# A four-layer transformer kernel: the load stage merged into linear attention, maxima pair by pair, early weights and statistics, score terms loaded between stores

### What is the reference?

```
x += linear_attention(layernorm(x))   # q,k,v = z W + b; per head (16 of 16 columns) 64 features exp(q F - max), same for k;
                                      # out = (q' (k'^T v)) / (q' sum k'), then a projection with bias
x += soft_mixture(layernorm(x))       # xn = LN(x)*gamma+beta; logits = (xn/|xn| * scale) @ (mu/|mu|), 256 slots (16 experts x 16)
                                      # dispatch = softmax over the experts, combine = softmax over the 256 slots
                                      # slots = dispatch^T xn; gelu(slots w1 + b1) w2 + b2; out = combine @ that
x += causal_attention(layernorm(x))   # q,k rotated by cos/sin of the position, 16 heads of 16 columns, softmax, output projection
x += top2_of_32_experts(layernorm(x))
```

### What does the change do?

- The stages "in" and "n1" and the first block of "la" are gone. In "la", SP loads batch 0 of x in four transfers, and DVE takes statistics as each lands, then a one-round root of 16 tiles. ACT issues mu, the weights, the biases, gamma, beta and the scale, squares mu and takes both roots. POOL clears the buffers, makes the identity and most of mu's norm; TensorE sums mu's squares in its `first`; DVE takes one reciprocal of mu's norm before `values(0)`. TensorE waits for all six weights at its third bank.
- In the last batch's slot 31 of "la", a two-round root of the 48 tiles of the first three batches is taken; the mixture's root at its head is gone. Instead a two-round root of the last 16 tiles follows the first batch's maxima.
- `maxima` is split: `column_maxima` takes a running maximum of two tiles at a time with `tensor_tensor`, `row_maxima_of` the row reductions of four tiles, with a semaphore of their own (`nrm_ready`). In batch 0 the row reductions move into `between(0..3)`.
- `XN` is one ring of 40 tiles; `normalise` waits for `ed_used` from pair 20 on.
- W, cos and sin of the projection are loaded by SP during the mixture (the angles once, for 16 tiles). In the last batch of the mixture, after the slot sums, the first 48 tiles' roots are taken in one round; those of the last 16 after quad 1 of the projection. "n3" is gone.
- In the projection the loops of DVE and ACT are written out. `load_terms` takes a list of its twelve transfers, and three of them are issued after each rotated store of `store(3)`. ACT writes the ones in four parts, at the end of each of the last four quads; the first of them waits for `ones_free`.
- `build` holds the projection's weights and the mixture's constants until after attention.

```diff
+            for k in range(4):
+                sp.dma_start(X[:, 4 * k:4 * k + 4, :], xv[0][:, 4 * k:4 * k + 4, :]).then_inc(first_in[k], 16)
+            sp.wait_ge(made, FM_ZERO)
+            for hl in range(8):
+                sp.dma_start(FM[hl * HD:(hl + 1) * HD, hl % 4 * M:(hl % 4 + 1) * M], io["pmT"]).then_inc(fm_sem, 16)
+            sp.wait_ge(fm_sem, 8 * 16)
+            sp.wait_ge(made, ZEROS)
...
+            for k in range(4):
+                dve.wait_ge(first_in[k], 16)
+                for t in range(4 * k, 4 * k + 4):
+                    v.bn_stats(st[:, t:t + 1, :], X[:, t:t + 1, :])
+            dve.drain()
+            newton_rstd(nc, dve, mean[:, 0:TPB], rstd[:, 0:TPB], st[:, 0:TPB, :], ln, ve_ready, root_ready, 0)
+            dve.drain()
...
+                dve.wait_ge(mu_rooted, 1)
+                v.reciprocal(tz, sq[:, 0, :]).then_inc(mu_inverted, 1)
+                dve.wait_ge(made, VX)
+                dve.wait_ge(w_sem, WEIGHTS)
...
+                    if not more and s == 2 * TPB - 1:
+                        done = slice(0, (B - 1) * TPB)
+                        newton_rstd(nc, dve, mean[:, done], rstd[:, done], st[:, done, :], ln, ve_ready, root_ready, B, 2)
...
+            act.dma_start(mu[:, :, :], io["mu"].rearrange("(c p) n -> p c n", p=P)).then_inc(mu_loaded, 16)
+            for dst, src in ((W[:, :, :], io["qkvT"].rearrange("(c p) n -> p c n", p=P)),
+                             (qb[:, :], io["qkv_b"][0:D].rearrange("(c p) -> p c", p=P)),
+                             (kb[:, :], io["qkv_b"][D:2 * D].rearrange("(c p) -> p c", p=P)),
+                             (vb[:, :], io["qkv_b"][2 * D:3 * D].partition_broadcast(P)),
+                             (pb[:, :], io["proj_b"].partition_broadcast(P)),
+                             (PW[:, :, :], io["projT"].rearrange("(c p) n -> p c n", p=P))):
+                with nc.allow_non_contiguous_dma(reason="a bias as columns, once"):
+                    act.dma_start(dst, src).then_inc(w_sem, 16)
...
+            act.wait_ge(mu_loaded, 16)
+            sc.activation(sq, mu[:, :, :], ACT.Square).then_inc(mu_squared, 1)
+            act.wait_ge(mu_summed, 1)
+            sc.activation(ty, R[3][:, 0:NS], ACT.Copy).then_inc(mu_copied, 1)
+            act.wait_ge(ve_ready, 1)
+            sc.activation(ln["t2"][:, 0:TPB], ln["ve"][:, 0:TPB], ACT.Sqrt).then_inc(root_ready, 1)
+            act.wait_ge(mu_kept, 1)
+            sc.activation(sq[:, 0, :], ty, ACT.Sqrt).then_inc(mu_rooted, 1)
+            act.wait_ge(w_sem, WEIGHTS)
+            act.wait_ge(rows_loaded, 48)
...
+                    if not more and s == 2 * TPB - 1:
+                        for r in range(2):
+                            act.wait_ge(ve_ready, B + r + 1)
+                            sc.activation(ln["t2"][:, :], ln["ve"][:, :], ACT.Sqrt).then_inc(root_ready, 1)
...
+            g.memset(FM[:, :], 0.0).then_inc(made, 1)
+            g.memset(ones[:, :], 1.0).then_inc(made, 1)
+            g.memset(ident[:, :], 0.0).then_inc(made, 1)
+            pool.wait_ge(made, IDENT - 1)
+            g.affine_select(out=ident[:, :], in_=ident[:, :], compare_op=ALU.not_equal, fill=1.0,
+                            base=0, pattern=[[-1, P]], channel_multiplier=1).then_inc(made, 1)
+            pool.wait_ge(made, IDENT)
+            g.tensor_copy(identb[:, :], ident[:, :]).then_inc(made, 1)
...
+            pool.wait_ge(mu_copied, 1)
+            g.tensor_scalar(ty, ty, 1e-24, None, ALU.max).then_inc(mu_kept, 1)
+            pool.wait_ge(mu_inverted, 1)
+            g.tensor_tensor(sq[:, 0, :], tz, tz, ALU.mult).then_inc(mu_step, 1)
...
+                        if b == 0 and n == 2:
+                            pe.wait_ge(w_sem, WEIGHTS)
...
+                pe.wait_ge(made, IDENT)
+                pe.wait_ge(mu_squared, 1)
+                for c in range(DC):
+                    last = mm(R[3][:, 0:NS], ones[:, :], sq[:, c, :], start=(c == 0), stop=(c == DC - 1))
+                last.then_inc(mu_summed, 1)
...
-    XN = [mem.sb(f"XN{u}", [P, TPB, D + 2]) for u in range(3)]
+    RING = 5 * TPB // 2
+    XN = mem.sb("XN", [P, RING, D + 2])
...
+            sp.wait_ge(loads, LOADED)
+            for c in range(3):
+                sp.dma_start(keep["W"][:, :, c * D:(c + 1) * D],
+                             io[("WqT", "WkT", "WvT")[c]].rearrange("(c p) n -> p c n", p=P)).then_inc(loads, 16)
+            for dst, src in ((keep["cos"], io["cos"]), (keep["sin"], io["sin"])):
+                sp.dma_start(dst[:, :, :], src.rearrange("(t p) j -> p t j", p=P)).then_inc(loads, 16)
+            sp.wait_ge(loads, LOADS)
...
+                if g >= RING // 2:
+                    ob, oi = (g - RING // 2) // PB, (g - RING // 2) % PB
+                    dve.wait_ge(ed_used, ob * QT + oi // 2 + 1)
...
-            def maxima(b, q):
+            def column_maxima(b, i):
+                dve.wait_ge(l_out, b * PB + i + 1)
+                if i == 1:
+                    v.tensor_tensor(cmq, L[b % 2][:, 0:2, :], L[b % 2][:, 2:4, :], ALU.max)
+                else:
+                    dve.drain()
+                    v.tensor_tensor(cmq, cmq, L[b % 2][:, 2 * i:2 * i + 2, :], ALU.max)
+                if i == PB - 1:
+                    dve.drain()
+                    v.tensor_tensor(cm[:, :], cmq[:, 0, :], cmq[:, 1, :], ALU.max).then_inc(cm_ready, 1)
+
+            def row_maxima_of(b, q):
                 dve.wait_ge(l_out, b * PB + 2 * q + 2)
-                v.tensor_reduce(cmq[:, q, :], L[b % 2][:, 4 * q:4 * q + 4, :].rearrange("p t n -> p n t"), AX, ALU.max)
-                v.tensor_reduce(nrm[b % 2][:, 4 * q:4 * q + 4], L[b % 2][:, 4 * q:4 * q + 4, :], AX, ALU.max, negate=True)
-                if q == QT - 1:
-                    dve.drain()
-                    v.tensor_reduce(cm[:, :], cmq[:, :, :].rearrange("p q n -> p n q"), AX, ALU.max).then_inc(cm_ready, 1)
+                v.tensor_reduce(nrm[b % 2][:, 4 * q:4 * q + 4], L[b % 2][:, 4 * q:4 * q + 4, :], AX, ALU.max, negate=True).then_inc(nrm_ready, 1)
...
-            newton_rstd(nc, dve, mean[:, :], rstd[:, :], st[:, :, :], ln, ve_ready, root_ready, 0, 2)
...
-            maxima(0, 0)
-            for g in range(PB + 1, EARLY):
-                normalise(g)
-            maxima(0, 1)
+            for k in range(1, 4):
+                normalise(PB + k)
+                column_maxima(0, 2 * k - 1)
+                column_maxima(0, 2 * k)
+            column_maxima(0, PB - 1)
             norm(part_of(1, 0))
-            maxima(0, 2)
-            maxima(0, 3)
+            late = slice(NT - TPB, NT)
+            newton_rstd(nc, dve, mean[:, late], rstd[:, late], st[:, late, :], ln, ve_ready, root_ready, 0, 2)
...
+                    if b == 0 and k < QT:
+                        row_maxima_of(0, k)
...
+                if b + 1 == B:
+                    done = slice(0, (B - 1) * TPB)
+                    newton_rstd(nc, dve, mean[:, done], rstd[:, done], st[:, done, :], {n: ln[n][:, done] for n in ln}, ve_ready, root_ready, NEWTONS, 1)
...
-                    maxima(b + 1, 0)
+                    for j in range(1, AHEAD):
+                        column_maxima(b + 1, j)
...
-                    for q in range(1, QT):
-                        if b + 1 < B and i == max(2 * q + 2 - AHEAD, q - 1):
-                            maxima(b + 1, q)
+                    if b + 1 < B:
+                        if AHEAD + i < PB:
+                            column_maxima(b + 1, AHEAD + i)
+                        if i % 2 == 0:
+                            row_maxima_of(b + 1, i // 2)
...
-                act.wait_ge(cm_ready, b + 1)
+                act.wait_ge(nrm_ready, b * QT + i // 2 + 1)
...
+                if b + 1 == B:
+                    done = slice(0, (B - 1) * TPB)
+                    act.wait_ge(ve_ready, NEWTONS + 1)
+                    sc.activation(ln["t2"][:, done], ln["ve"][:, done], ACT.Sqrt).then_inc(root_ready, 1)
...
-            for c in range(3):
-                sp.dma_start(W[:, :, c * D:(c + 1) * D],
-                             io[("WqT", "WkT", "WvT")[c]].rearrange("(c p) n -> p c n", p=P)).then_inc(w_loaded, 16)
-            for b in range(B):
-                for dst, src in ((cos, io["cos"]), (sin, io["sin"])):
-                    sp.dma_start(dst[:, b * TPB:(b + 1) * TPB, :], src.rearrange("(t p) j -> p t j", p=P)).then_inc(angles_loaded, 16)
...
+            def store(b, beside=None):
...
+                    if beside is not None:
+                        beside(q)
...
-            load_terms(sp, keep, 0, keep["QT0"], keep["KT0"], slice(0, N), first_out)
-            store(3)
+            store(3, lambda q: load_terms(sp, keep, 0, keep["QT0"], keep["KT0"], slice(0, N), first_out, range(3 * q, 3 * q + 3)))
...
+            late = slice(NT - TPB, NT)
+            newton_rstd(nc, dve, mean[:, late], rstd[:, late], st[:, late, :], ln, ve_ready, root_ready, 0, 1)
+            for q in range(2, NQ):
```

(26 more changed lines are left out.)

218 lines of the change are left out of this document (75 added, 143 removed).

### What does the profiler show before the change?

One profiled execution on the slowest core, in us unless ns is written; L12 is line 12 of the kernel. 1 busy time (PEld: TensorE's weight loads), 2 busy tenths in 40 slices (PEclk: granted clock), 3 DMA queues, 4 the chain that ended last, 5 costly groups with the idle time before them and its releaser, 6 DMA issues. The chain is left out here.

```text
span 2876.7 us, 63834 instructions
## 1 busy us (share of the span) xinstructions
PE 2434.0 (85%) x24666; PEld 1390.0 (48%) x24666; DVE 1590.5 (55%) x2576; ACT 1791.4 (62%) x2672; POOL 728.6 (25%) x991
## 2 busy tenths in 40 slices
PE   4888788887577859955999999999999997788982
PEld 2555555554466646633333333333333336676771
DVE  4767858577766536745555454455545435850123
ACT  1443534444455434524999999999999992365541
POOL 0303012030000006753211111222121110467366
PEclk9999999999789879987999999999999998899996
DMA  5820000000100013473566666556666604668787
GB/s 181 281 92 1 1 1 1 1 1 1 34 1 1 1 19 106 150 149 98 109 116 129 118 124 117 103 102 128 121 119 126 112 10 131 197 229 289 258 280 261
DMA packets 264327, 309.19 MB, mean 107 GB/s; under 512 B 112880, under 2 KB 192496, under 8 KB 263920
## 3 DMA queue, kind: packets, MB, share of 16 engines
q1 hardware_dynamic: 251056, 271.20, 38.4%
q0 software_dynamic: 12288, 33.57, 3.4%
q10 hardware_dynamic: 704, 0.53, 0.1%
HBM read 157.62 MB, written 147.59 MB: 106 GB/s over the span
## 5 line engine op out<-in xcount | busy, mean ns | idle before, releaser
L1780 ACT ACTIVATE at_PT<-at_pS 128x1024 f32<-128x1024 f32 (+2 forms) x1152 | 1001.7, 1269 | 7.4 <-PE at_pS L1807 7.4
L1638 POOL TENSOR_SCALAR_AFFINE_SELECT at_PT<-at_PT 128x256 f32<-128x256 f32 (+1 forms) x384 | 195.8, 519 | 819.6 <-ACT at_PT L1780 819.3
L1807 PE MATMUL at_pS<-hd_QT,hd_KT 99*32 99x512 bf16 (+3 forms) x5120 | 315.5, 351 | 6.6 <-DVE at_QT L1752 5.0
L1807 PE MATMUL at_pS<-at_QT,at_KT 99*32 99x512 bf16 (+3 forms) x5120 | 314.5, 348 | 1.5
L1728 DVE COPY at_OT<-at_pO 128x512 f32<-128x512 f32 x64 | 44.2, 691 | 473.2 <-PE at_pO L1825 468.7
L1825 PE MATMUL at_pO<-at_PT,at_V 128*32 128x512 f32 (+3 forms) x2560 | 285.3, 528 | 1.1 <-issue 0.8
L1825 PE MATMUL at_pO<-at_PT,hd_V 128*32 128x512 f32 (+3 forms) x2560 | 284.2, 529 | 0.0
L1807 PEld LDWEIGHTS at_pS<-hd_QT,hd_KT 99*32 99x32 bf16 x5120 | 108.3, 95 | 270.1 <-ACT at_PT L1780 179.6
L2351 PE MATMUL tl_bank<-tl_W,tl_xT 128*128 x896 | 225.7, 391 | 14.6 <-issue 14.0
L1807 PEld LDWEIGHTS at_pS<-at_QT,at_KT 99*32 99x32 bf16 x5120 | 109.8, 95 | 262.0 <-ACT at_PT L1780 176.9
L521 ACT ACTIVATE la_ft<-la_ft 128x1024 f32<-128x1024 f32 x128 | 135.2, 1056 | 161.4 <-DVE la_ft L374 161.2
(11 more groups left out here) (342 smaller groups left out, 4092.9 us busy)
## 6 DMA issues: line engine op xcount, KB each, us to landing
tl_xin<-rows_in SPq DMA_DIRECT2D x56, 512.0 KB, 5.7
rows_out<-tl_yout SPq DMA_DIRECT2D x56, 512.0 KB, 3.7
score_terms<-at_parts SPq DMA_DIRECT2D x60, 384.0 KB, 4.9
rows_in<-la_zeros SPq DMA_DIRECT2D x8, 2048.0 KB
rotated_qk<-qk_qkT SPq DMA_DIRECT2D x16, 1024.0 KB, 4.3
at_qk<-rotated_qk SPq DMA_DIRECT2D x60, 256.0 KB, 4.4
rows_in<-la_zeros SPq DMA_DIRECT2D x4, 3072.0 KB
values<-qk_rv SPq DMA_DIRECT2D x64, 192.0 KB, 4.6
```

The lines of the kernel that those rows point to most:

```text
L1638: nc.gpsimd.affine_select(out=d, in_=d, compare_op=ALU.is_ge, fill=0.0, base=0, pattern=of, channel_multiplier=-1).then_inc(masked, 1)
L1780: nc.scalar.activation(PT[u % 6][:, 0:banks, 0:width], pS[u % 3][:, 0:banks, 0:width], ACT.Exp, scale=HD ** -0.5).then_inc(exp_done, 1)
L1807: last = mm(pS[u % 3][r:r + 32, b, col:col + 512 - off], KT[par][0:KS, h, kb * P + r:kb * P + r + 32], QT[par][0:KS, h, c * 512 + off:(c + ...
```

### How long did it take before?

| what | us |
|---|---|
| median of 3 runs | 2876.14 (2870.61 to 2881.19) |
| the profiled execution, its own time | 2879.09 |
| its span, first to last instruction | 2876.7 |
| busy: PE / PEld | 2434.0 (85%) / 1390.0 (48%) |
| busy: DVE / ACT / POOL | 1590.5 (55%) / 1791.4 (62%) / 728.6 (25%) |

### Faster or slower?

The kernel now needs 1.6% less time.

The changed kernel takes 2829.95 us, the median of 8 runs (2828.65 to 2831.97), against 2876.53 for the kernel before (2870.61 to 2882.01, 8 runs): a ratio of 0.9839, 95% interval 0.9827 to 0.9851. It is faster by 46.6 us, 1.6%, and the two kernels' runs do not overlap. The forecast was 2831, with a range of 2806 to 2858. The profiled execution took 2827.38 with a span of 2825.6, 51.7 us under that of before; before's profiled execution lies 2.6 us over its median and this one 2.6 under, so 5 of the 51.7 are the choice of executions.

What follows compares the result with a forecast made beforehand. It took waits at the stage joints, in the mixture, on SyncE's queue and in DMA before attention as the bound. Terms summed to -45.9 us from the profiled 2879.09, 2833; adjusted for the median, it said 2831, range 2806 to 2858.

Steps and rivals of the forecast that it cites:

- Start: Start of linear attention: first normalised tile at 21 instead of 36.41 us, worth -15.4 us (-19.6 to -14.2).
- Joint: Linear attention into mixture: moved Newton root delays the tail 6.8 us, head saves 7.2; sum -0.4 (-7.2 to +1).
- Mixture: Mixture stage: slot sums -4.4 us, three batch ends -8, first batch 0, last batch +1.6.
- Batch ends: Mixture's three batch ends: cheaper maxima of the last quad save 2.7 us each, -8 in all (-11 to -4).
- Slot sums: Mixture: pairwise maximum shortens TensorE's wait for DVE's maxima by 2.2 us in two batches, -4.4 (-6.6 to -2.2).
- First batch: Mixture's first batch: cheaper column maxima and moved row reductions against an added two-round Newton, 0 us (-3 to +4).
- Projection: Projection's start: first tile 19.8 us earlier, root after quad 1 costs +2.5 (0 to 3.1); sum -17.3 (-19.8 to -15).
- Term loads: Projection's end: first late store gains 21 us, but two quads stretch by 4.3 each; net -2 (-11 to +6).
- A: Rival: the term loads hide wholly in the projection's quads, that part gives -11 us, total 2822; chance 0.19.
- B: Rival: at the start, weights on ACT's queue come late and TensorE stands at the third bank, 2844 to 2852; chance 0.15.
- C: Rival: code of the projection's written-out loops arrives late, 4.6 us in each of 14 quads, 2895; chance 0.04.
- D: Rival: something unforeseen in the joints between stages leaves half the gain, about 2856 us; chance 0.07.

### Why was the prediction right?

The time came out 1 us from the forecast, but by steps that missed on both sides. By the marks the gain up to the bound stage is 53.8, not 45.9: by its own parts the prediction was 7.9 short, and that the time hit so closely is luck.

1. **Start: mechanism right, 2.1 low.** -17.5 within -19.6 to -14.2. X's landing lay between the two ends because the weights shared the engines, as the run with the waiting weights shows. The 11.0 us that the near end is made of is a median over all four batches' loads, not the first one's time; in that run the last of X was there by 10.8 at the latest, not 11.8.
2. **Joint: mechanism right, both terms mis-sized.** The tail was priced at +6.8 and cost 7.4: the copies came 6.4 late, and TensorE took 6.66 for the last products instead of 5.19, at a granted clock of 0.60 instead of 0.77. This last is not shown to come from the root: the products take 6.51 in the run with the split root, and 5.32 in the run with column reductions, whose code is the same up to there. The head gave 6.4, not 7.2. The sum, +1.2, lies just over the upper bound of +1. The split root gives 5.3 of the tail's 7.4 back.
3. **Mixture: low by 8 us.** The last batch came as predicted (+2.2 of +1.6, in its bounds). *Batch ends*, "1.88 + 1.21 + 1.88 become 0.69 + 1.21 + 0.45", is the step that failed: it counted the last quad alone and gave -8 for the three; they gave -12.2, over the bound of -11. In the kernel before DVE does not idle from 846.24 on, that is from the quad before the last, so a backlog stood in front of the reductions that were priced; putting the reductions back costs 9.5 at the ends. *Slot sums*: -4.1 of -4.4 hits in the sum alone. The prediction had -2.2, -2.2 and 0 for the three batches, and the trace has -0.2, -3.3 and -0.6. The product that it read, with TensorE's 4.79 us, did give what it said (-2.6 of -2.2), but the stretch in front of it, which now holds the four row reductions, is 2.4 longer. *First batch*, predicted 0, had these row reductions in its sum: -4.5 up to the column and +2.4 behind it are -2.1, inside -3 to +4; the slot sums without them are -6.5, at the end of their bounds. In three other runs with the same code in the mixture that stretch takes 31.7 us, only 0.6 longer than before. Either is less than the reductions' own 4.8, so they do fall partly on waits, as the prediction said; no run takes them out, so this is read from the traces alone.
4. **Projection: the joint right, the root mis-sized.** The first tile came 19.9 earlier (predicted 19.8). The root was priced at +2.5, at most 3.1, by a root that ran with POOL idle; it cost 4.5. It took 4.7 us on DVE beside POOL's tensor operations, of which three lengthened steps are 1.5, and TensorE idled 3.31 and then ran its products in 3.16 instead of 1.88. The run with the roots moved takes all of it back. The price came from the wrong neighbour: same instructions, other company. The Trainium skill, "SBUF — State Buffer", section "SBUF: two separate sides", says that DVE and GpSimd share one pair of ports under an exclusive lock: against an instruction of DVE in a mode that uses both pairs, or with two inputs in SBUF, whichever engine starts first blocks the other for the whole instruction. The trace agrees, in that the steps of 0.65 and 0.81 us end with POOL's instruction, at 1039.25 and 1040.06 against 1039.22 and 1040.03.
5. **Term loads: near in sum and in every gap, for a reason that was half of it.** -1.4 of -2, as 8.7 gained by the loads' places and 7.3 lost. "4.3 more" per quad came from a 1 MB load ahead of the values, and quads of 17.8 followed. But the loads alone cost 7.0 there and the ones, which the prediction charged to the last quad only, 3.7; they overlap to 4.7. The step that was missing is that a wait on ACT can be spent on other work of ACT's.
6. **Elsewhere.** -1.8 between the first rotated store and quad 12's: the loops written out take 13.09 us in every quad, where before every second took 13.23 to 13.27, and the quad behind the 1 MB load takes 16.29 instead of 17.44. And +2.7 behind the bound stage. Nothing was predicted for either.

The misses of the start (-2.1), the mixture (-8) and the quads (-1.8) are larger than those of the joint, the projection's root and the term loads (+4.2). The time hit nonetheless, for two reasons outside these terms: 2.7 were lost behind the bound stage, and the profiled executions lie 2.6 over and 2.6 under their medians, of which the prediction took off 2 for the one of before.

The rivals: A, loads wholly hidden, fell for this order (quads of 17.8) and came true in a better one. B, weights too late for the third bank, fell: TensorE goes through linear attention's first products from 23.13 on without a pause. C, code arriving late in the loops written out, fell: undisturbed quads take 13.09, no more than before (13.09 to 13.27). D's half gain fell.

### What carries over to other kernels?

Price a moved step by a row where its neighbours run too: the same Newton steps took 0.17 us alone and up to 0.81 beside POOL, and a stall of 1.9 us in a TensorE that was otherwise busy cost 3.7, as its granted clock fell with it (0.53 over the four products behind it). When an engine loses work, count back to the last point where it was idle, not to the last instruction in front of the wait: the backlog goes too. In a queue in order, put bulk loads behind the store that the next tile waits for, not ahead of it; here that, with the ones moved behind the last quad and the first head's values behind the wait for terms, was worth 28.8 us.

### What did the runs show of the hardware?

The price of a short stall on TensorE was not expected at this size: with 1.92 or 1.93 us of idling, four products go from 1.88 to between 2.91 and 3.68 us; with 2.50 idle to 3.36, with 3.31 idle to 3.16, and with 0.73 idle only to 1.98. So from 1.9 us of idling up, the price doesn't grow with the idle time in these cases; what sets it stays open.

Attention and the rest, whose code is the same, took longer after the change. From the first step of the bound stage to the end it is 1534.9 us in the one profiled execution of the kernel before and 1537.6 in the one after; in twelve further profiled executions of kernels with the change 1536.8 to 1542.7. With a single trace of the kernel before and a spread of 6 us among the others, a difference of 2.7 is not shown to be the change's. Windows of 250 us in attention's first part, before and then after (PE, PEld, DVE, ACT, POOL busy; PEclk, DMA share, GB/s):

```profile
1368.00:1618.00 250.00, 248.44 (x3811) 92.69 (x3803) 127.66 (x140) 249.41 (x287) 47.73 (x94) 0.99 0.62 118
```

```profile
1314.60:1564.60 250.00, 245.66 (x3735) 92.22 (x3728) 127.83 (x140) 245.54 (x282) 46.23 (x90) 0.98 0.67 118
```

ACT loses 3.9 us in it after the change, and the DMA engines are busy for 0.67 of the time instead of 0.62 at the same 118 GB/s. Whether the one causes the other was not tried; it stays open.
